# Moving the set-up of a softmax attention's first group into the projection stage, and loading its stacks by column block

**Trace summary.** The page is one execution under the profiler, slowest core; times in us unless marked ns, Lnnn a source line. Parts: engine busy times, 40 slices in busy tenths (PEclk is TensorE's granted clock), DMA queues, the critical chain, the costliest instruction groups (busy, mean ns, idle before and its releaser), DMA issues. The chain is left out here.

```text
span 2010.3 us, 30237 instructions
## 1 busy us (share of the span) xinstructions
PE 1777.4 (88%) x10496; PEld 1272.7 (63%) x10497; DVE 1016.1 (51%) x1987; ACT 752.9 (37%) x1378; POOL 593.1 (30%) x528
## 2 busy tenths in 40 slices
PE   6999988994999979979999578699999999999960
PEld 5888877992544434444444266487877887878750
DVE  5666654223776766656674158514144144242428
ACT  3222224330255545545556433314144244142411
POOL 2422110002266646646667546100000000000015
PEclk9999998995599989989999889799999999999985
DMA  5222233547600060070000185504044144040128
GB/s 211 75 74 100 74 122 131 178 157 181 134 25 7 21 138 12 1 158 6 7 12 12 45 303 203 213 31 162 26 156 150 46 153 158 31 156 28 35 76 279
DMA packets 106708, 205.28 MB, mean 102 GB/s; under 512 B 11648, under 2 KB 45568, under 8 KB 103424
## 3 DMA queue, kind: packets, MB, share of 16 engines
q1 hardware_dynamic: 82640, 126.41, 20.9%
q0 software_dynamic: 17792, 67.11, 9.0%
q10 hardware_dynamic: 6192, 10.69, 1.4%
HBM read 135.89 MB, written 68.16 MB: 102 GB/s over the span
## 5 line engine op out<-in xcount | busy, mean ns | idle before, releaser
L1268 ACT ACTIVATE sa_probs<-sa_psS 128x512 f32<-128x512 f32 (+1 forms) x640 | 322.7, 558 | 337.0 <-PE sa_psS L1220 175.5
L1295 POOL TENSOR_TENSOR sa_pair_sum<-sa_probs 128x512 f32<-128x512 f32 (+1 forms) x320 | 369.3, 1169 | 258.3 <-ACT sa_probs L1268 256.9
L1329 DVE TENSOR_REDUCE sa_piece_max<-sa_psM 128x1 f32<-128x512 f32 (+3 forms) x640 | 354.3, 600 | 176.4 <-PE sa_psM L1195 109.8
L1195 PE MATMUL sa_psM<-sa_k_st,sa_q_st 96*128 96x512 f32 (+3 forms) x640 | 250.7, 442 | 30.0 <-DVE sa_maskT L1318 16.4
L1215 PE MATMUL sa_psS<-sa_q_st,sa_k_st 97*128 97x512 f32 (+1 forms) x640 | 247.9, 428 | 22.9 <-DMA sa_q_st<-sa_shift 20.9
L1215 PEld LDWEIGHTS sa_psS<-sa_q_st,sa_k_st 97*128 97x128 f32 x640 | 124.1, 198 | 112.2 <-ACT sa_probs L1268 70.7
L1195 PEld LDWEIGHTS sa_psM<-sa_k_st,sa_q_st 96*128 96x128 f32 x640 | 128.7, 212 | 103.3 <-issue 66.5
L2052 DVE TENSOR_TENSOR ex_inner<-ex_gate,ex_psU 128x512 f32<-128x512 f32 x72 | 49.3, 686 | 249.6 <-PE ex_psU L161 249.6
L1235 PE MATMUL sa_psO<-sa_probs,sa_v 128*32 128x512 f32 (+1 forms) x1280 | 158.6, 567 | 7.3 <-ACT sa_values L1275 6.7
L1897 POOL DMA_DIRECT2D raw_g<-L_ffn_WgT_in x7 | 5.3, 761 | 457.3 <-DVE ex_lo_g L2042 457.3
L2056 DVE TENSOR_TENSOR ex_innerT_lo<-ex_psT,ex_innerT_hi 128x512 fp32r<-128x512 f32 x72 | 46.3, 684 | 168.5 <-ACT ex_innerT_hi L1988 168.5
(11 more groups left out here) (254 smaller groups left out, 3457.9 us busy)
## 6 DMA issues: line engine op xcount, KB each, us to landing
raw_g<-L_ffn_WgT_in POOLq DMA_DIRECT2D x8, 2048.0 KB, 9.2
raw_u<-L_ffn_WuT_in POOLq DMA_DIRECT2D x8, 2048.0 KB, 9.9
raw_d<-L_ffn_WdT_in POOLq DMA_DIRECT2D x8, 2048.0 KB, 11.4
ex_x<-rows_dram SPq DMA_DIRECT2D x44, 256.0 KB, 2.7
outs_dram<-la_zeros SPq DMA_DIRECT2D x8, 1280.0 KB, 5.5
outs_dram<-ex_y ACTq DMA_DIRECT2D x36, 256.0 KB, 2.0
sa_k_st<-k_hi_dram SPq DMA_DIRECT2D x32, 256.0 KB, 10.6
sa_q_st<-q_hi_dram SPq DMA_DIRECT2D x32, 256.0 KB, 13.5
```

What stands on the lines that cost most here:

```text
L1195: ins = nc.tensor.matmul(bank[:, 0:width], q_st[own][j][0:R, tile * P:(tile + 1) * P], k_st[own][j][0:R, p * QB:p * QB + width], start=Tru ...
L1268: nc.scalar.activation(probs[i % 2][j][:, r, first:QB], psS[u % NB][:, first:QB], ACT.Exp, scale=SCALE).then_inc(probs_ready, 1)
L1295: nc.gpsimd.tensor_tensor(pair_sum[i % 2][j][:, first:QB], probs[i % 2][j][:, 0, first:QB], probs[i % 2][j][:, 1, first:QB], ALU.add).then ...
L1329: nc.vector.reduce_max(piece_max[:, j, t, p:p + 1], psM[at % TAKES % NB][:, 0:width], AX_X).then_inc(max_taken, 1)
```

**Starting point.**

- median of 3 runs: 2008.04 us (2005.85 to 2010.52)
- profiled execution: 2011.94 us, span 2010.3 us
- TensorE matmul busy: 1777.4 us (88%)
- VectorE / ScalarE / GpSimd busy: 1016.1 (51%) / 752.9 (37%) / 593.1 us (30%)
- mean granted clock of TensorE: 0.935

**Reference program.**

```python
xn = _rmsnorm(x, w_ln1)
q = (xn @ Wq.T).reshape(b, s, NUM_HEADS, HEAD_DIM)      # and k, v in the same way
scale = 1.0 / np.sqrt(HEAD_DIM)
attn = jnp.einsum('bqhd,bkhd->bhqk', q, k) * scale
causal = jnp.tril(jnp.ones((s, s), bool))
attn = jnp.where(causal[None, None], attn, -jnp.inf)
attn = jax.nn.softmax(attn, axis=-1)
h = jnp.einsum('bhqk,bkhd->bqhd', attn, v).reshape(b, s, hid)
x = residual + h @ Wo.T
...
return residual + moe_out          # eight experts, two for each token
```

**Modification.**

- The stacks of the even groups, the masks and their semaphores are placed before the projections; the linear attention's split weights use the stacks' memory.
- During the projections GpSimd loads the two mask constants, writes the ones row of the first group's four k stacks, and loads the first group's stacks by column blocks of 512 tokens: for each of 4 blocks, when two 256-token blocks of q and k are stored, 4 heads x (2 loads for k, 3 for q). VectorE makes the 16-bit masks.
- For the later groups SyncE loads one head's part of one column block per pair, at pairs 2 to 17 of the group before, and v by column block behind each fourth. TensorE waits for one column block and head at a time.
- The copy of k's high part into two places is one broadcast load, so a head has 5 loads for each column block instead of 6 for its whole length.
- RAMP goes from 12 to 5.

```diff
-RAMP = 12
+RAMP = 5
...
+    def load_k(self, eng, n, b, c, j, loaded):
+        rows, cols = bass.ds(n * P + j * D, D), slice(c * QB, (c + 1) * QB)
+        stack = self.k_st[b][j]
+        eng.dma_start(stack[0:2 * D, cols].bitcast(F32), self.k_hi[rows, cols].unsqueeze(0).to_broadcast([2, D, QB])).then_inc(loaded, 16)
+        eng.dma_start(stack[2 * D:3 * D, cols].bitcast(F32), self.k_lo[rows, cols]).then_inc(loaded, 16)
+
+    def load_q(self, eng, n, b, c, j, loaded):
+        rows, cols = bass.ds(n * P + j * D, D), slice(c * QB, (c + 1) * QB)
+        for i, part in enumerate((self.q_hi, self.q_lo, self.q_hi)):
+            eng.dma_start(self.q_st[b][j][i * D:(i + 1) * D, cols].bitcast(F32), part[rows, cols]).then_inc(loaded, 16)
...
+        w_hi = [tile[:].rearrange("p (k n) -> p k n", k=KT) for tile in g.q_st[0]]
+        w_lo = [tile[:].rearrange("p (k n) -> p k n", k=KT) for tile in g.k_st[0]]
...
+            @block.gpsimd
+            def _(pool):
+                pool.dma_start(later[:], g.ins["c_later"]).then_inc(masks_loaded, 16)
+                pool.dma_start(laterT[:], g.ins["c_laterT"]).then_inc(masks_loaded, 16)
+                for j in range(HG):
+                    nc.gpsimd.memset(g.k_st[0][j][3 * D:3 * D + 1, :].bitcast(F32), 1.0).then_inc(row_set, 1)
+                for c in range(NQ):
+                    for n in range(2):
+                        pool.wait_ge(qk_stored[n], 32 * QB // NB * (c + 1))
+                    for j in range(HG):
+                        g.load_k(pool, 0, 0, c, j, g.first_loaded[c][j])
+                        g.load_q(pool, 0, 0, c, j, g.first_loaded[c][j])
+                pool.wait_ge(row_set, HG)
...
+                def masks():
+                    nc.vector.memset(g.maskT16[:, 0:P], MASKED).then_inc(masks_ready, 1)
+                    nc.vector.tensor_copy(g.sa_ident[:], ident[:]).then_inc(masks_ready, 1)
+                    nc.vector.tensor_copy(g.ident16[:], ident[:]).then_inc(masks_ready, 1)
+                    dve.wait_ge(masks_loaded, 32)
+                    nc.vector.tensor_copy(g.mask16[:], later[:]).then_inc(masks_ready, 1)
+                    nc.vector.tensor_copy(g.maskT16[:, P:2 * P], laterT[:]).then_inc(masks_ready, 1)
...
+                if u == 5 and 2 <= p < 2 + NQ * HG and not last:
+                    plan.append(("load", (p - 2) // HG, (p - 2) % HG))
...
+        def load_v(eng, n, b, c):
+            eng.dma_start(v[b][:, c * TQ:(c + 1) * TQ, :],
+                          g.v[c * QB:(c + 1) * QB, bass.ds(n * P, P)].rearrange("(t p) n -> p t n", p=P)).then_inc(v_loaded[b][c], 16)
...
-                def load(n, b):
-                    for j in range(HG):
-                        rows = bass.ds(n * P + j * D, D)
-                        for i, part in enumerate((g.k_hi, g.k_hi, g.k_lo)):
-                            sp.dma_start(k_st[b][j][i * D:(i + 1) * D, :].bitcast(F32), part[rows, :]).then_inc(stack_loaded[b][j], 16)
-                        for i, part in enumerate((g.q_hi, g.q_lo, g.q_hi)):
-                            sp.dma_start(q_st[b][j][i * D:(i + 1) * D, :].bitcast(F32), part[rows, :]).then_inc(stack_loaded[b][j], 16)
-                    sp.dma_start(v[b][:], g.v[:, bass.ds(n * P, P)].rearrange("(t p) n -> p t n", p=P)).then_inc(v_loaded[b], 16)
...
-                            if isinstance(n, int) and n == 0 and q == 1:
-                                load(1, 1)
+                        elif item[0] == "load":
+                            _, c, j = item
+                            g.load_k(sp, n + 1, 1 - b, c, j, stack_loaded[1 - b][c][j])
+                            g.load_q(sp, n + 1, 1 - b, c, j, stack_loaded[1 - b][c][j])
+                            if j == HG - 1:
+                                load_v(sp, n + 1, 1 - b, c)
...
-                            if q < 0 and not last:
-
-                                load(n + 1, 1 - b)
-
-                load(0, 0)
+
+                for c in range(NQ):
+                    load_v(sp, 0, 0, c)
...
-                            if q % NQ == 0 and t == 0:
-
-                                uses = m + 1 if q < NQ or b == 0 else m + 2
-                                pe.wait_ge(stack_loaded[own][j], 16 * STACK_LOADS * uses)
+                            if t == 0 and p == 0:
+
+                                uses = m + (q >= NQ) if b == 0 else m + 1
+                                if own == 0 and isinstance(n, int) and n == 0:
+                                    pe.wait_ge(g.first_loaded[q % NQ][j], 16 * STACK_LOADS)
+                                else:
+                                    pe.wait_ge(stack_loaded[own][q % NQ][j], 16 * STACK_LOADS * uses)
...
-                                    if q == 0:
-                                        pe.wait_ge(v_loaded[own], 16 * (m + 1))
+                                if i == 2 * (q % NQ):
+                                    uses = m + 1 if q >= 0 or b == 1 else m
+                                    pe.wait_ge(v_loaded[own][q % NQ], 16 * uses)
...
-                pe.wait_ge(consts, 48)
-                pe.wait_ge(masks_ready, MASKS)
...
-                for tile, name in ((ident, "c_ident"), (later, "c_later"), (laterT, "c_laterT")):
-                    act.dma_start(tile[:], g.ins[name]).then_inc(consts, 16)
...
-                for b in range(2):
-                    for j in range(HG):
-                        nc.gpsimd.memset(k_st[b][j][R:R + 1, :].bitcast(F32), 1.0).then_inc(ones_ready, 1)
-                pool.wait_ge(ones_ready, 2 * HG)
+                for j in range(HG):
+                    nc.gpsimd.memset(k_st[1][j][R:R + 1, :].bitcast(F32), 1.0).then_inc(ones_ready, 1)
+                pool.wait_ge(ones_ready, HG)
```

More of the change, by code:

```diff
@@ L122, in place_stage, with place_stacks, stacks @@
         self.ffn_loaded = [self.semaphore(nc, f"ffn_loaded{n}") for n in range(3)]
+    def place_stacks(self, nc, ctx):
+        self.q_st = [self.stacks(nc, ctx, "q0"), None]
+        self.k_st = [self.stacks(nc, ctx, "k0"), None]
+        self.sa_ident = ctx.enter_context(nc.sbuf_tensor("sa_ident", [P, P], F32))
+        self.ident16 = ctx.enter_context(nc.sbuf_tensor("ident16", [P, P], BF16))
+        self.mask16 = ctx.enter_context(nc.sbuf_tensor("mask16", [P, P], BF16))
+        self.maskT16 = ctx.enter_context(nc.sbuf_tensor("maskT16", [P, 2 * P], BF16))
+        self.stack_loaded = [[[self.semaphore(nc, f"stack_loaded{b}{c}{j}") for j in range(HG)] for c in range(NQ)] for b in range(2)]
+        self.first_loaded = [[self.semaphore(nc, f"first_loaded{c}{j}") for j in range(HG)] for c in range(NQ)]
+    def stacks(self, nc, ctx, name):
+        return [ctx.enter_context(nc.sbuf_tensor(f"stack_{name}{j}", [P, T], F32R)) for j in range(HG)]
+    def load_k(self, eng, n, b, c, j, loaded):
[7 more added lines that the diff above has]
+            eng.dma_start(self.q_st[b][j][i * D:(i + 1) * D, cols].bitcast(F32), part[rows, cols]).then_inc(loaded, 16)
     def place_experts(self, nc, ctx):
@@ L180, in sem @@
             return g.semaphore(nc, "la_" + name)
-        w_hi = [sb(f"w{n}_hi", [P, KT, E], F32R) for n in "qkvo"]
-        w_lo = [sb(f"w{n}_lo", [P, KT, E], F32R) for n in "qkvo"]
+        w_hi = [tile[:].rearrange("p (k n) -> p k n", k=KT) for tile in g.q_st[0]]
+        w_lo = [tile[:].rearrange("p (k n) -> p k n", k=KT) for tile in g.k_st[0]]
         ident = g.ident
@@ L770, in softmax_inputs @@
         v_out = sb("v_out", [P, TT, E])
+        later = sb("later", [P, P])
+        laterT = sb("laterT", [P, P])
         psX = [ps(f"psX{t}", [P, KT, P]) for t in range(TT)]
@@ L793, in softmax_inputs @@
         v_stored = sem("v_stored")
+        masks_loaded = sem("masks_loaded")
+        masks_ready = sem("masks_ready")
+        row_set = sem("row_set")
         def run(eng, front, step):
@@ L966, in front @@
                     split_weights(2)
+                    masks()
+                def masks():
[5 more added lines that the diff above has]
+                    nc.vector.tensor_copy(g.maskT16[:, P:2 * P], laterT[:]).then_inc(masks_ready, 1)
                 def step(c, b, more):
@@ L981, in _ @@
                 run(dve, front, step)
+                dve.wait_ge(masks_ready, 5)
 def softmax_plan(first, last):
@@ L1057, in softmax_attention @@
         NB = 3
-        q_st = [[sb(f"q_st{b}{j}", [R + 1, T], F32R) for j in range(HG)] for b in range(2)]
-        k_st = [[sb(f"k_st{b}{j}", [R + 1, T], F32R) for j in range(HG)] for b in range(2)]
+        g.q_st[1] = g.stacks(nc, ctx, "q1")
+        g.k_st[1] = g.stacks(nc, ctx, "k1")
+        q_st, k_st, stack_loaded = g.q_st, g.k_st, g.stack_loaded
+        ident, ident16, mask16, maskT16 = g.sa_ident, g.ident16, g.mask16, g.maskT16
         v = [sb(f"v{b}", [P, NT, P]) for b in range(2)]
@@ L1063, in softmax_attention @@
         pair_sum = [[sb(f"pair_sum{b}{j}", [P, QB]) for j in range(HG)] for b in range(2)]
[L1064 to L1069, removed]
```

(31 more changed lines are left out.)

**Outcome.** The kernel now needs 1.2% less time.

The changed kernel took 1982.07 us (median; 1980.78 to 1983.98), the kernel before 2007.45 us beside it: a ratio of 0.9875, 95% interval 0.9863 to 0.9887, or 25.4 us less. The profiled executions have spans of 1980.0 us and 2010.3 us; a single pair may differ from the medians by some microseconds.

A forecast was written before the change was run, and what follows sets the result against it. The prediction took the kernel, where the change acts, as bound by a handover, not arithmetic. Its terms, 12 (handover) + 10 (RAMP) + 26 (later groups), gave 48 us, of which it took 46: 1962 us, range 1940 to 1986.

The forecast's parts named there:

- The term for the later groups: Second and third groups: loads spread by column block end both shift-row stalls, 13 us each, 26 us for two.
- the two for the first group: First group: 12 us from masks and stacks being ready at the handover, 10 us from scores brought forward between maxima.
- The start of TensorE: Handover: GpSimd's 20 issues at 761 ns take about 15 us, so TensorE starts at about 473 us, hardly earlier.
- The 16 takes: First block: 16 maxima run without waits in 11 us; transposition at about 484 us, 12 us gained.
- the lower RAMP: First group: scores come forward between maxima, up to two pairs of 8 us more done; 10 us counted.
- Slower SyncE, the way to the other side: GpSimd issues of 3 us or more and delayed shift rows: start slips 45 us, about 2015 us; slower 0.04.

**Why the prediction was right in its range and direction, and which of its terms were off.**

The prediction was 1962 us, 1940 to 1986; 1982.07 us were measured. It lies near the slow end of the range: 46 us were forecast and 25.4 came. The term for the later groups was right; the two for the first group, 22 us together, gave 1.4 us, and that the time still fell inside is owed to the width of the range.

**Main cause.** The gain is that the shift rows (the negated maxima that SyncE writes into the stacks by 2 KB loads, and that the scores wait for) no longer stand behind a burst of 24 loads of 256 KB and one of 1 MB. Before, TensorE waited for them for 9.7 us in the second group and 10.2 us in the third, and its clock went to 0.50 behind each wait; after, no such wait is left there and the clock stays at 1.00 from 720 to 740 us. With only the burst put back in the changed kernel, the waits of 9.6 us returned in both groups and the kernel took 2006.27 us, 24.2 us more than the changed one. The traces give the same: the changed kernel's lead grows by 13.1 us across the first of the two places and by 13.2 us across the second. The prediction's term for this, 2 x 13 = 26 us (10.4 us idle and about 3 us of slow clock each), was right, though it divided by two a sum of 20.9 us that held a third wait, of 1.0 us, in the first group.

On the order of transfers, the Trainium skill's page "DMA: Bandwidth & Descriptors", section "Two DMAs through the same engine are not ordered", says that within one queue of one DMA engine descriptors start in order. The traces agree that the rows came after what was issued before them: issued at 710.81 us behind the burst they kept SyncE until 734.20 us, and with no burst ahead of them for 3.7 us. They show more than an order of descriptors: the maxima were ready 6.4 us before SyncE was through with issuing the burst, and the first row's issue itself then took 18.90 us. What held that issue is not shown.

**The start of TensorE: mis-sized.** The prediction saw that GpSimd must issue 20 loads before the stage can end, took 761 ns for each from loads of 2 MB and put the first take at about 473 us. It came at 479.42 us. The last k store landed 4.0 us after its issue, where the sum left 5, and an issue took only 0.53 us (10.6 us for 20 instead of 15.2), but two things were not in the sum. After the last issue the stage's end was held for another 9.0 us; with the same loads issued by ScalarE the next stage began 0.4 us after the last issue, and the kernel took 1970.61 us. And the projections ended 2.9 us later, since GpSimd's memsets of the ones row made VectorE's two normalising operations take 3.91 us instead of 0.88; with the memsets moved behind the first column block's loads they took 0.88 us again and the kernel took 1978.14 us. With these 20 loads moved to SyncE in the next stage, where they aren't needed for another 50 us or so, the first take came at 462.31 us and the kernel took 1963.03 us. So the 20 loads at that place cost 19.0 us, which used up what the early set-up gained.

**The 16 takes: right.** The first block's 16 matmuls of maxima were estimated at 11 us without waits for stacks and took 10.8 us, from 479.4 to 490.2 us, instead of 22.6 us. The transposition behind them came 5.9 us earlier, not 12, for the late start alone.

**RAMP: wrong in sign.** The prediction counted 10 us of gain for the lower RAMP (fewer takes for each head in the first group, so that scores come earlier), as scores would be done between the maxima while VectorE sets the pace. With RAMP 12 in the changed kernel it took 1976.17 us, so RAMP 5 costs 5.9 us. The step that failed is that TensorE had time to spare: from 520 to 530 us of the kernel before, where the prediction took VectorE's 8.62 us of 10 for the pace, TensorE was busy for 9.88 us at a clock of 0.50. What the traces show in its place is a wait. The first shift rows allow scores at about 495 us with either RAMP; with 5 TensorE was there early, stood still for 3.2 us instead of 0.9, and the takes behind the scores in its program came late, so that VectorE had nothing to do for 3.97 us instead of 1.17. From 490 to 560 us VectorE was busy for 52.4 us with RAMP 5 and for 56.0 us with RAMP 12. That this explains the cost is read from the two traces; no run isolates it, and it accounts for 3.7 of the 5.9 us.

**The sum.** In place of 12 + 10 + 26 = 48 us stand 5.9 us for the start, 5.9 us lost by RAMP and about 24 us for the burst, together 24 us of the 25.4 measured. The largest error is RAMP's, 16 us; the start's is 6. With the burst put back, the rest of the change was only 1.4 us faster than the kernel before. The change was a gain only by the way in which it loads the later groups.

**Slower SyncE, the way to the other side.** The prediction's fear that 3 us for each GpSimd issue and new delays of the shift rows would give 2015 us didn't come true (by its own terms such a case comes to about 2031 us: 45 us later, less the 12 and 10, from 2008). SyncE's extra issues, 0.42 to 0.6 us each, held nothing up that shows: behind the first group no wait for the shift rows is left.

**What to carry to other kernels.**

A small transfer that the critical path waits for must not be issued behind megabytes that nobody needs yet: split the large load into pieces and issue them between the small ones (the runs changed size and time of the loads together). Work that an engine does early inside a stage is free only if it ends before the stage's barrier; move out of the stage whatever isn't needed at the start of the next one (here 20 loads, 19.0 us). Before you bring work forward on an engine, look at when its inputs arrive: if they come later, the engine stands still before it, and what is placed behind it is late for the others (here 3.2 us of waiting instead of 0.9). Judge such an order by how often the engine that is fed runs short, not by how early other work is done.

**What was not expected of the hardware.**

- After GpSimd's last DMA issue the end of the stage was held for 9.0 us, at least 3.4 us of them after the DMA queues had gone idle; after ScalarE's last issue it was 0.4 us. With the 20 loads moved out of the stage, GpSimd's last issue lay 28 us before the end and there was no hold: TensorE's gap was 3.85 us, against 3.8 us from its last matmul to the next stage in the kernel before. What exactly is waited for stays open.
- A GpSimd memset of one partition (1x2048, four in 7.60 us) made two VectorE operations from SBUF to SBUF take 3.91 us instead of 0.88. The Trainium skill's page "SBUF — State Buffer", section "Who interferes with whom", says that VectorE in a two-port mode, which `tensor_scalar` can enter, and GpSimd share a port pair that one of them holds for a whole instruction while the other blocks. The traces agree: the two operations ran beside the memsets and were 3.0 us longer together, and 0.88 us again with the memsets moved. Which mode they ran in, no trace shows.
- The kernel with RAMP 5 had the higher granted clock from 490 to 530 us (0.67 against 0.50) and was still the slower one, by 5.9 us: the higher clock did not make up for TensorE's longer wait and the order of its work.
